# An attention block on one core: TensorE turns the first key tile's probability blocks, VectorE and DMAs turn the other fourteen

## What was changed

Of each step's 18 blocks, the four of key tile 0 (two heads, big and small) are turned by TensorE with the identity into `proj_bank` and kept in `probsT` by ScalarE. The other fourteen go by VectorE and DMAs as before. Key tile 0 is therefore kept in its natural order, with a mask of its own, and its high and low parts are copied by one more instruction. `probs` gets two buffers, and `raw` two instead of four. The inverse sums are turned into the other half of `o_out`. ScalarE copies the whole of `o_out` to `o_raw`, and GpSimd multiplies outputs by inverse sums.

```diff
-SLOTS = BLOCKS + 2
+BY_PE = 4
+BY_DVE = BLOCKS - BY_PE
-FOLDS = 3
+FOLDS = 4
+def pe_slot(big, h):
+    return 2 * h + big
+def dve_slot(n, big, h):
+    small_w, big_w = widths(n)
+    return 2 * (small_w - 1) + h * (big_w - 1) if big else h * (small_w - 1)
+def key_parts(half):
+    return [(0, 128, False), (128, HALF, True)] if half == 0 else [(0, HALF, True)]
...
-        raw = sb("raw", [128, 4, HALF])
+        raw = sb("raw", [128, 2, HALF])
-        work = sb("work", [128, 3 * BLOCKS * 128])
-        probs, *folded = [work[:, i * BLOCKS * 128:(i + 1) * BLOCKS * 128] for i in range(3)]
-        probsT = sb("probsT", [128, 2, SLOTS * 128])
+        work = sb("work", [128, 2 * (BLOCKS + BY_DVE) * 128])
+        probs = [work[:, i * BLOCKS * 128:(i + 1) * BLOCKS * 128] for i in range(2)]
+        folded = [work[:, (2 * BLOCKS + i * BY_DVE) * 128:(2 * BLOCKS + i * BY_DVE + BY_DVE) * 128] for i in range(2)]
+        probsT = sb("probsT", [128, 2, BLOCKS * 128])
-        inv_wide = sb("inv_wide", [128, 2, 4, D])
+        inv_wide = sb("inv_wide", [128, 4, D])
+        o_raw = sb("o_raw", [128, HALF])
...
                 for a in range(QUADS):
-                    sp.dma_start(dst[:, a, 2 * QUAD:], src[QUAD * a:QUAD * a + QUAD, :, :]).then_inc(fold_in[s % 2], 16)
+                    sp.dma_start(dst[:, a, BY_PE * QUAD:], src[QUAD * a:QUAD * a + QUAD, :, :]).then_inc(fold_in[s % 2], 16)
...
-            def turn_sums(b, g, s, at_last):
+            def turn_first(b, g, s, at_last):
+                n = s % STEPS_P
...
-                pe.wait_ge(sum_spread, sigma + 1)
-                for big in range(2):
-                    inv = inv_wide[:, s % 2, 2 - 2 * big:4 - 2 * big, :].rearrange("p h d -> p (h d)")
-                    ins = nc.tensor.transpose(proj_bank[:, big * 128:big * 128 + 128], inv, ident)
+                pe.wait_ge(exp_done, 4 * sigma + 8)
+                for h in range(2):
+                    for big in range(2):
+                        at, q = pe_slot(big, h) * 128, block_at(n, big, h) * 128
+                        ins = nc.tensor.transpose(proj_bank[:, at:at + 128], probs[s % 2][:, q:q + 128], ident)
                 ins.then_inc(turn_full, 1)
             def outputs(b, g, s):
...
+                pe.wait_ge(o_kept, sigma + 2)
+                pe.wait_ge(sum_spread, sigma + 3)
+                for big in range(2):
+                    inv = inv_wide[:, 2 - 2 * big:4 - 2 * big, :].rearrange("p h d -> p (h d)")
+                    nc.tensor.transpose(o_out[:, 256 + big * 128:384 + big * 128], inv, ident)
                 pe.wait_ge(turn_kept, sigma + 1)
                 pe.wait_ge(fold_in[s % 2], fold_landed(b, g, s))
-                pe.wait_ge(o_kept, sigma + 2)
...
# ScalarE
-            def keep_raw(b, g, k, src):
+            def keep_raw(b, g, k, src, dst):
...
-                act.wait_ge(rope_sum, r - before + 1 + ROPES_G)
-                A(raw[:, k % 4, :], src[:, :], ACT.Copy).then_inc(raw_kept, 1)
+                if not isinstance(g, int) or r >= PROJ_A:
+                    act.wait_ge(rope_sum, r - 1 + ROPES_G)
+                A(dst, src[:, :], ACT.Copy).then_inc(raw_kept, 1)
...
-                if big and depth:
-                    act.wait_ge(fold_done, FOLDS * sigma)
+                if big and depth > 1:
+                    act.wait_ge(fold_done, FOLDS * sigma - FOLDS)
+                    act.wait_ge(turn_full, sigma + 1)
...
             def keep_turned(b, g, s):
...
-                act.wait_ge(o_kept, sigma + 1)
-                A(dst, proj_bank[:, 0:256].rearrange("p (k c i) -> p k c i", c=QUADS, i=QUAD), ACT.Copy).then_inc(turn_kept, 1)
+                A(dst, proj_bank[:, :].rearrange("p (k c i) -> p k c i", c=QUADS, i=QUAD), ACT.Copy).then_inc(turn_kept, 1)
+            def keep_outputs(b, g, s):
+                sigma = step_index(b, g, s)
+                act.wait_ge(pv_done, sigma + 3)
+                act.wait_ge(o_scaled, sigma + 1)
+                A(o_raw[:], o_out[:, :], ACT.Copy).then_inc(o_kept, 1)
...
                 exponentials(b, g, s, 0, depth)
+                if depth > 1:
+                    keep_outputs(b, *earlier(g, s, 2))
...
# GpSimd
             def spread_sums(b, g, s):
                 sigma = step_index(b, g, s)
                 pool.wait_ge(sum_inverted, sigma + 1)
-                pool.wait_ge(turn_full, sigma + 1)
+                pool.wait_ge(pv_done, sigma + 2)
...
+            def scale_outputs(b, g, s):
...
+                pool.wait_ge(o_kept, step_index(b, g, s) + 3)
+                out_t, inv_t = (o_raw[:, n * 256:n * 256 + 256].rearrange("p (a t) -> p a t", a=2) for n in range(2))
+                P.tensor_tensor(dst, out_t, inv_t, ALU.mult).then_inc(o_scaled, 1)
             def step(b, g, s, last, depth):
-                if depth > 0:
-                    spread_sums(b, *earlier(g, s, 1))
...
                     P.tensor_tensor(roped[:, c, :], roped[:, c, :], turned[:, c, :], ALU.add).then_inc(rope_sum, 1)
+                if depth > 0:
+                    spread_sums(b, *earlier(g, s, 1))
+                if depth > 1:
+                    scale_outputs(b, *earlier(g, s, 2))
...
# VectorE
             def invert_sums(b, g, s):
                 dve.wait_ge(exp_done, 4 * step_index(b, g, s) + 8)
+                dve.wait_ge(sum_spread, step_index(b, g, s) + 1)
...
-            def fold(s, first, end):
+            def fold(s, big, h):
+                n = s % STEPS_P
+                at, first, end = dve_slot(n, big, h), block_at(n, big, h) + 1, block_at(n, big, h) + widths(n)[big]
...
-            def keep_outputs(b, g, s):
...
-                V.tensor_tensor(dst.rearrange("p a (c i) -> p a c i", i=QUAD), out_t, inv_t, ALU.mult).then_inc(o_kept, 1)
             def attend(b, g, s, last, depth):
...
-                if depth > 1:
-                    keep_outputs(b, *earlier(g, s, 2))
```

More of the change, by code:

```diff
@@ L45 @@
 CHUNKS = B * S // HALF
-C_IDB, C_TRIQ, C_BF = 0, 128, 256
+C_IDB, C_TRIQ, C_TRI0, C_BF = 0, 128, 256, 384
 def rope_index(b, g, k):
@@ L136, in build @@
         ones = cf[:, C_ONES:C_ONES + D]
-        tri_q = cb[:, C_TRIQ:C_TRIQ + 128]
+        tri_q, tri_0 = cb[:, C_TRIQ:C_TRIQ + 128], cb[:, C_TRI0:C_TRI0 + 128]
         biases = sb("biases", [128, 6])
@@ L176, in build @@
         cb_raw = attnT[:, 2:4, :, :].rearrange("p s a t -> p (s a t)")[:, 0:C_BF]
-        ninth = [work[:, n * HALF:n * HALF + HALF] for n in range(10)]
+        ninth = [work[:, n * HALF:n * HALF + HALF] for n in range(16)]
         x2T = [raw[:, n, :] for n in range(2)]
-        hT, aT = raw[:, 2, :], raw[:, 3, :]
+        hT, aT = ninth[10], ninth[11]
         h3T, a2T = turned[:, 0, :], turned[:, 1, :]
@@ L201, in w_pair @@
             return [w[at // HALF][:, at % HALF:at % HALF + 128] for w in (w_high_at, w_low_at)]
+        first_raw = [raw[:, 0, :], raw[:, 1, :], ninth[9], ninth[10]]
         first_roped = [roped[:, 0, :], roped[:, 1, :], ninth[5], ninth[6]]
@@ L234, in build @@
         turn_full, turn_kept, pv_done, o_kept = map(sem, ("turn_full", "turn_kept", "pv_done", "o_kept"))
-        fold_done = sem("fold_done")
+        fold_done, o_scaled = map(sem, ("fold_done", "o_scaled"))
         fold_in = [sem(f"fold_in{i}") for i in range(2)]
@@ L279, in norm_range, with low_keys @@
             return (CT, 4 * CT) if n == 0 else (CT, 2 * CT) if n == 1 else (0, 2 * CT if n + 2 < CHUNKS else CT)
+        def low_keys(eng, half, src):
+            for first, end, folds in key_parts(half):
+                cols = slice(half * HALF + first, half * HALF + end)
+                dst, high, x = kl[0][:, cols], kk[0][:, cols], src[:, first:end]
+                if folds:
+                    dst, high, x = key_slots(dst), key_slots(high), key_order(x)
+                ins = eng.tensor_tensor(dst, x, high, ALU.subtract)
+            return ins
         ITEMS_END = 4 * STEPS_B * B
@@ L326, in swap_pairs @@
                 for odd in range(2):
-                    sp.dma_start(turned[odd:128:2, c, :], raw[1 - odd:128:2, k % 4, :]).then_inc(swapped[c], 16)
+                    sp.dma_start(turned[odd:128:2, c, :], raw[1 - odd:128:2, c, :]).then_inc(swapped[c], 16)
             def move_folds(b, g, s):
@@ L385, in _ @@
                 for odd in range(2):
-                    sp.dma_start(first_turned[k][odd:128:2, :], raw[1 - odd:128:2, k, :]).then_inc(swapped_first[k], 16)
+                    sp.dma_start(first_turned[k][odd:128:2, :], first_raw[k][1 - odd:128:2, :]).then_inc(swapped_first[k], 16)
             for b in range(1, B):
@@ L495, in score_rows @@
                 for h in range(2):
-                    mm(dst[h][:, tile:tile + 128], identb, tri_q, start=False, stop=True).then_inc(rows_full, 1)
-            def turn_sums(b, g, s, at_last):
+                    mm(dst[h][:, tile:tile + 128], identb, tri_q if tile else tri_0, start=False, stop=True).then_inc(rows_full, 1)
+            def turn_first(b, g, s, at_last):
+                n = s % STEPS_P
```

(96 more changed lines are left out.)

3 lines of the change are left out of this document (removed).

## The program it belongs to

```python
q = (hidden_states @ Wq).reshape(b, s, H, D).transpose(0, 2, 1, 3)
k = (hidden_states @ Wk).reshape(b, s, HKV, D).transpose(0, 2, 1, 3)
v = (hidden_states @ Wv).reshape(b, s, HKV, D).transpose(0, 2, 1, 3)
q = _apply_rope(q, cos, sin)
k = _apply_rope(k, cos, sin)
qg = q.reshape(b, HKV, G, s, D)
scores = jnp.einsum('bkgqd,bkpd->bkgqp', qg, k) * scale
scores = jnp.where(causal, scores, jnp.float32(-1e+30))
probs = jax.nn.softmax(scores, axis=-1)
out = jnp.einsum('bkgqp,bkpd->bkgqd', probs, v).reshape(b, H, s, D)
out = out.transpose(0, 2, 1, 3).reshape(b, s, H * D)
return out @ Wo
```

## Baseline

| | before |
|---|---|
| median of three runs | 1405.79 us |
| the profiled execution | 1402.58 us |
| its span in the profile | 1400.6 us |
| PE busy | 1118.7 us (80%) |
| VectorE (DVE) busy | 975.8 us (70%) |
| ScalarE (ACT) busy | 694.2 us (50%) |
| GpSimd (POOL) busy | 583.1 us (42%) |
| DMA queue q1, share of 16 engines' span | 67.6% |
| granted TensorE clock, mean | 0.929 |
| from 60 to 1100 us: PE, DVE, ACT, POOL busy | 815.72, 751.56, 541.03, 482.25 us |
| the same stretch: DMA share, GB/s | 0.82, 194 |

### One profiled run, no edit

One profiled execution on the slowest core, in us unless ns is written; L12 is line 12 of the kernel. 1 busy time (PEld: TensorE's weight loads), 2 busy tenths in 40 slices (PEclk: granted clock), 3 DMA queues, 4 the chain that ended last, 5 costly groups with the idle time before them and its releaser, 6 DMA issues.

```text
span 1400.6 us, 25297 instructions
## 1 busy us (share of the span) xinstructions
PE 1118.7 (80%) x8200; PEld 771.8 (55%) x8200; DVE 975.8 (70%) x1733; ACT 694.2 (50%) x1597; POOL 583.1 (42%) x573
## 2 busy tenths in 40 slices
PE   4877877788777777877878779778787699999996
PEld 2555545566555555755545557555555475655663
DVE  6777767674677779577777784777777636677754
ACT  3555555544455555355555553545555344444444
POOL 1354454433545554254545362545353112333332
PEclk7799999899899999999999999989999899999999
DMA  6688888885888888678888875888887511112220
GB/s 214 156 198 207 209 194 214 226 196 118 209 191 219 197 216 186 152 178 205 196 210 187 220 179 128 192 212 197 220 200 185 137 61 61 61 69 77 106 91 23
DMA packets 154169, 234.55 MB, mean 167 GB/s; under 512 B 48368, under 2 KB 71024, under 8 KB 152944
## 3 DMA queue, kind: packets, MB, share of 16 engines
q1 hardware_dynamic: 152896, 233.24, 67.6%
q10 hardware_dynamic: 1200, 0.39, 0.1%
HBM read 23.99 MB, written 2.23 MB: 19 GB/s over the span
## 4 chain that ended last, share of the span: by engine, by line
PE 39%; SPq 13%; DVE 13%; DMA 13%; issue 11%; ACT 7%; POOL 3%; ACTq 0%; DVEq 0%; POOLq 0%
PE o_out L532 13%; DMA probsT<-work 9%; SPq L337 8%; PE rows L493 4%; DMA turned<-raw 4%; SPq L327 3%; DVE neg_max L1133 3%; DVE work L1148 3%; PE o_out L682 3%; ACT work L764 2%; PE o_out L452 2%; PE rows L435 2%; PE rows L437 2%; PE rows L436 2%; SPq L310 2%
## 5 line engine op out<-in xcount | busy, mean ns | idle before, releaser
L532 PE MATMUL o_out<-probsT,v_g 128*64 128x128 f32 (+1 forms) x3328 | 339.2, 365 | 171.5 <-DMA probsT<-work 78.3
L1148 DVE STREAM_TRANSPOSE work<-work 128x1024 f32<-128x1024 f32 (+5 forms) x384 | 355.8, 952 | 62.8 <-DMA probsT<-work 49.3
L532 PEld LDWEIGHTS o_out<-probsT,v_g 128*64 128x64 f32 x3328 | 257.3, 161 | 247.4 <-issue 128.8
L1133 DVE TENSOR_REDUCE neg_max<-rows 128x1 f32<-128x1024 f32 (+3 forms) x256 | 249.5, 1016 | 139.4 <-PE rows L496 139.2
L764 ACT ACTIVATE work<-rows,neg_max 128x1024 f32<-128x1024 f32 (+3 forms) x256 | 242.6, 951 | 202.3 <-DVE neg_max L1133 202.1
L976 POOL TENSOR_TENSOR turned<-turned,cf 128x512 f32<-128x512 f32 x92 | 100.6, 1094 | 195.7 <-DMA turned<-raw 195.7
L996 POOL COPY inv_wide<-inv_sum 128x256 f32<-128x256 f32 x128 | 51.0, 399 | 278.2 <-DVE inv_sum L1142 277.7
L764 ACT ACTIVATE work<-small,neg_max 128x128 f32<-128x128 f32 (+3 forms) x256 | 133.3, 534 | 0.0
L1014 POOL TENSOR_TENSOR roped<-roped,turned 128x512 f32<-128x512 f32 x92 | 117.8, 1281 | 13.3
L493 PE MATMUL rows<-kk,qh 64*128 64x512 f32 (+2 forms) x512 | 108.6, 420 | 14.5 <-issue 10.6
L1175 DVE TENSOR_TENSOR attnT<-o_out,probsT 128x256 f32 (+1 forms) x128 | 52.3, 409 | 96.7 <-PE o_out L532 96.4
(11 more groups left out here) (184 smaller groups left out, 1959.3 us busy)
## 6 DMA issues: line engine op xcount, KB each, us to landing
probsT<-work SPq DMA_DIRECT2D x512, 288.0 KB, 5.2
turned<-raw SPq DMA_DIRECT2D x188, 128.0 KB, 2.9
kk<-kk SPq DMA_DIRECT2D x16, 512.0 KB, 5.2
kl<-kl SPq DMA_DIRECT2D x16, 512.0 KB, 6.3
v_g<-v_all SPq DMA_DIRECT2D x32, 256.0 KB, 5.1
probsT<-scratch SPq DMA_DIRECT2D x4, 2048.0 KB, 7.6
attnT<-scratch SPq DMA_DIRECT2D x4, 2048.0 KB, 7.1
slab_a<-w_qk SPq DMA_DIRECT2D x15, 256.0 KB, 4.6
```

What stands on the lines that cost most here:

```text
L532: ins = mm(dst.rearrange("p (k c i) -> p k c i", c=QUADS, i=QUAD), v_g[p][:, t, :], x, start=t == 0, stop=t == big_w - 1)
L1133: V.tensor_reduce(neg_max[:, s % 2, h:h + 1], rows[h][:, 0:big_w * 128], AX_X, ALU.max, negate=True).then_inc(max_ready, 1)
L1148: V.transpose(dst, src).then_inc(fold_done, 1)
```

## Forecast, written ahead of the run

The prediction took the cycle of turns, fold transfers and outputs to bound the attention: some 60 us gained in waiting steps, 40 us lost in others, net about -20 us with a little from VectorE's relief: 1385 us, range 1345 to 1425.

## Measured

New time over old: 0.9393, so faster.

The kernel after took 1320.49 us (median of four runs, 1313.33 to 1325.11), the kernel before 1406.01 us: a ratio of 0.9393, 95% interval 0.9339 to 0.9446.

What follows compares the result with a forecast made beforehand.

Steps and rivals of the forecast that it cites:

- the sign: Whole kernel: faster, net about -20 us; chance of faster by over 0.5% put at 0.60.
- the cycle of VectorE's turns, SyncE's transfers and TensorE's outputs: Attention steps: turns, four transfers, then the multiply by values, which frees the buffer of two steps later; fold transfers 9%, issue 8%.
- landings to shrink with the bytes: Fold transfers: bytes fall by 22%; a 5.2 us landing shrinking likewise saves 1.1 us a step.
- in how many steps the transfers hold TensorE: Attention steps: TensorE stands for fold transfers in 74 of some 124, 119.1 us in all, 1.6 us each.
- the other 50 steps: Attention steps without a wait for folds: the added transposes cost 0.8 us each, 40 us.
- The gain per step: In the 74 waiting steps: transposes fill idle time, the earlier landing leaves 0.8 us, some 60 us.
- the transposes cost: TensorE: six float32 transposes a step instead of two; four more are about 0.8 us.
- VectorE's relief: VectorE: turns lose up to 79 of 355.8 us, and the final multiply goes to GpSimd; a little gain.
- GpSimd's multiply: GpSimd: the multiply it takes over costs about half of 1.09 us a step, with room for it.
- The second probability buffer: Exponentials: gives little, as each waits anyway for its maxima, which VectorE takes after the same folds.
- The other side: SyncE's issue and queueing set landings; all 124 steps pay 0.2 to 0.3 us: 1435 us; slower by over 0.5%: 0.27.

## Looking back

### Why the forecast had the sign and missed the size

**The main cause.** The bytes of the fold transfers, the DMAs of SyncE that bring the turned probability blocks to TensorE. With 14 instead of 18 blocks moved and nothing else changed (four blocks of probabilities left out), the kernel before took 1292.85 us, 0.921 of its time; the whole change gives 0.9393. Everything else in the change, taken together, costs about 26 us (14 to 38).

**Right: what bounds the attention.** The forecast named the cycle of VectorE's turns, SyncE's transfers and TensorE's outputs, and expected landings to shrink with the bytes. They did, from a median of 5.2 to one of 4.1 us.

**Wrong, the step that failed: in how many steps the transfers hold TensorE.** The forecast counted 74 of 124 steps, gave each 0.8 us of gain, 60 us in all, and charged the other 50 steps 0.8 us each, 40 us. The 74 are the sum of two rows of waits for these transfers, 46 of TensorE's matmuls (72.7 us) and 28 of its weight loads (46.4 us). The loads run ahead of the matmuls of the same outputs, so that one wait can stand in both rows, as here in the timeline of before:

```profile
148.19 2.18 PE L532 MATMUL o_out<-probsT,v_g 128*64 128x256 f32 x32 [2.01 <-DMA probsT<-work]
148.19 1.94 PEld L532 LDWEIGHTS o_out<-probsT,v_g 128*64 128x64 f32 x32 [2.25 <-DMA probsT<-work]
```

Told apart by step, the two rows are of 48 steps. With 48 instead of 74 the forecast's own sum would have been some 38 us of gain against 61 us of loss, a slower kernel: that its sign was right is in part luck.

For the waits that the profile puts down to others belonged to these transfers too. At 703.10 us TensorE had stood 2.49 us ahead of its outputs, by the profile for "issue", that is with no releaser shown. The last of the step's four fold transfers was issued at 697.44 us and landed 5.6 us later, at 703.01:

```profile
703.10 3.79 PE L532 MATMUL o_out<-probsT,v_g 128*64 128x256 f32 x28 [2.49 <-issue]
```

```profile
L337 SPq DMA_DIRECT2D probsT<-work x4: 586/1063/1907, 694.6 to 697.4; - x4
...
DMA to landing us min/median/max: 4.1/5.4/5.6
```

With the landings of all 512 fold transfers set beside the first matmul of each step, TensorE stood ahead of the outputs for over 0.15 us in 100 of 128 steps (48 put down to folds, 38 to "issue", 14 to ScalarE), 171.2 us in all, and each time the outputs began 0.04 to 0.26 us after the last landing. With the bytes alone reduced these waits were 58, of 74.9 us, and in after 42, of 42.5 us. So the transfers held TensorE in nearly four steps of five. But 100 steps with the forecast's 0.8 us on either side give no more than 58 us less (80 less 22), and two more terms were too small:

- The gain per step. The forecast took 1.1 us from the landing of one transfer. TensorE needs the last of four, issued one behind the other, and from the first issue to the last landing it took 8.63 us on average before, 7.08 us with the bytes alone and 7.09 in after: 1.5 us less. The third and fourth issue of a step got shorter too, from medians of 1532 and 1824 ns to 960 and 1288 ns with the bytes alone.
- A wait costs TensorE twice. In before, it stood from 700.6 to 703.1 us, then did the 28 matmuls of a step's outputs in 3.79 us, where the 24 of the next step took 2.17 us. By the table of windows (columns: span, busy time of PE, PEld, DVE, ACT, POOL with instructions, granted clock, DMA share, GB/s) the clock was full in the last microsecond of the idle stretch, fell to half, 1.2 GHz, as the matmuls began, and was full again after 707 us:

```profile
702.00:703.00 1.00, 0.00 (x0) 0.00 (x0) 0.00 (x0) 1.00 (x4) 0.00 (x0) 1.00 0.66 242
703.00:704.00 1.00, 0.90 (x5) 0.61 (x7) 0.88 (x2) 0.41 (x2) 0.30 (x1) 0.51 0.78 98
704.00:705.00 1.00, 1.00 (x8) 0.68 (x6) 0.69 (x1) 0.00 (x0) 0.86 (x2) 0.50 0.89 168
705.00:706.00 1.00, 1.00 (x14) 1.00 (x12) 0.00 (x0) 0.00 (x0) 1.00 (x1) 0.50 1.05 145
706.00:707.00 1.00, 1.00 (x14) 0.83 (x12) 0.00 (x0) 0.63 (x1) 0.21 (x1) 0.79 0.87 219
```

  Over the kernel the outputs' matmuls were busy for 339.2 us before, 308.0 with the bytes alone, 298.6 in after; the mean granted clock went from 0.929 to 0.954 and 0.955. The Trainium skill, TensorE: Matmul & The Clock Gate, "What's actually happening", says of this clock that "the default state is throttled, and activity releases the throttle"; the rows agree. The forecast had no term for these 31 to 41 us.

With the bytes alone the sum closes: from the first to the last outputs the kernel took 108 us less, 96.5 us of it idle time ahead of the outputs (171.5 to 75.0) and 31 us the outputs' faster matmuls, while TensorE's other idle time grew by 19 us.

The other transfers of SyncE got faster as well. The swaps of the rotation, unchanged at 128 KB, landed after 2.1 instead of 2.9 us, and GpSimd's wait for them fell from 195.7 to 107 us with the bytes alone, and to 117.0 us in after. That this gave TensorE anything isn't shown: its waits for GpSimd's low parts of the queries, which come out of the rotation, rose from 20.4 to 30.6 us with the bytes alone. How much of the faster landing is SyncE's order and how much the DMA engines' rate stays open. SyncE's single issues filled 803 of the 1023 us from 33 to 1056 us before, and 606 of 949 in after. With the swaps issued by ScalarE the kernel took 1534.59 us, 9% more: swaps landed later (4.8 us), ScalarE stood at its issues, and TensorE waited 91.0 us for ScalarE's copies, so that run doesn't tell. The Trainium skill, DMA: Bandwidth & Descriptors, "Issuing engines are not separate DMA queues", says that such transfers end up on the same 16 engines whoever starts them; folds that landed after 5.4 us with the swaps moved away, and 5.2 us before, are in line with it.

**Right in kind: the transposes cost.** The forecast put four more per step at 0.8 us. Their rows add 84.7 us of busy time in all (83.6 us for the probabilities and 52.1 for the inverse sums, where those took 51.0 before), 0.66 us a step. TensorE's idle time between the first and the last outputs fell by 108 us in after, and its busy time rose by 24 us, so that much of this work went into time that had been idle, as forecast. That the rest of the change costs 26 us includes these transposes, ScalarE's and GpSimd's added work and VectorE's relief; these were not tried one by one. GpSimd's multiply, put at about half of 1.09 us, took 0.74 us.

**Right: what hardly counts.** VectorE's relief was given little. Moving its multiply behind the next small fold, in most steps, gave 1.2% (0.9883, 0.9814 to 0.9952), and putting VectorE's old wait for the outputs back into the kernel after cost nothing (0.9321 beside 0.9393). The second probability buffer was not tried by itself.

**The other side** named in the forecast, landings that don't shrink with their bytes, did not come about: the medians were 5.2, 4.7, 4.1 and 3.1 us for 18, 16, 14 and 10 blocks.

### What to carry to other kernels

Set the landings of a transfer beside the start of the work that needs it before counting who waits: here 100 steps of 128 waited, where the names of the releasers gave 48, and adding the rows of matmuls and weight loads gave 74. Price a saved byte over the whole path, from the first issue of a group of transfers to its last landing. Leaving out part of one transfer is a run of one line and gives the ceiling of such a change; here it showed that the gain per block fades, 35, 21 and 12 us. Count a wait of TensorE with the slower matmuls behind it.

### What the runs showed of the hardware

- Of the four issues that SyncE makes in a row, the first two had medians of 586 and 603 ns whether a transfer had 288, 256, 224 or 160 KB; the third had 1532, 1240, 960 and 609 ns, the fourth 1824, 1600, 1288 and 694 ns. Over all four the medians were 1084, 977, 759 and 604 ns, and the minimum was 542 ns in every run.
- A landing of a transfer between partitions went with its bytes, 3.1 us for 160 KB and 5.2 us for 288 KB, and other transfers on the queue got faster too (128 KB swaps: 2.9 to 2.1 us).
- The matmuls of one step's outputs took 2.17 to 2.25 us at full granted clock (86 steps of before) and 3.99 to 4.11 us at half (7 steps).
- Issued by ScalarE, the same swaps landed later (4.8 us) than from SyncE, behind its folds (2.9 us).
- GpSimd's multiply of 128x256 took 735 ns, not half of the 1.09 us of 128x512.
